# Input scale of the rounded product on VectorE in place of ScalarE, with a new order on every engine

## The chip, the cores and the metric

The kernel runs on one core of a Trainium2 chip. TensorE (PE), VectorE (DVE), ScalarE (ACT) and the DMA queues of SyncE (SP) work side by side, each through its own list of instructions in a fixed order, and wait for each other only through semaphores. The metric is the device time of one execution in microseconds (us), lower is better.

## The reference

A small two-layer network over 8 sequences of 512 tokens with 128 channels. Every block is followed by a layer norm of the block's sum with its input:

```python
x = layernorm(x + scan_block(x))      # projections, conv + silu, softplus/sigmoid gates, linear recurrence, W_out
x = layernorm(x + rounded_product(x)) # the block that the change touches
x = layernorm(x + attention(x))       # softmax of -0.5 * squared distance of q and k, over 8 sequences
x = layernorm(x + channel_mix(x))     # sigmoid(xr W_r) * (relu(xk W_k)^2 W_v)
```

The rounded product rounds its input to an 8-bit float and multiplies:

```python
x_q  = clip(x / input_scale, -448, 448)
x_dq = x_q.astype(float8_e4m3fn).astype(x.dtype) * input_scale
out  = einsum('bsi,oi->bso', x_dq, weight_fp8 * weight_scale) + bias
```

## The kernel before

Activations lie with channels on the 128 partitions. The 4096 tokens are cut into 8 chunks of 512 (64 positions of all 8 sequences), and each chunk goes through all four blocks, so that late work of early chunks runs beside early work of late chunks. The recurrence and the shift by one token in the last block tie each chunk to the one before.

What is a loop over chunks elsewhere is here a list of steps per engine. `pipeline(...)` takes, for each step, a tuple with the place of every chunk in that engine's order, sorts all places and issues the steps in that order. Nothing is decided on the chip: an engine that waits in one step holds everything behind it. The PSUM banks of TensorE's results come from a string `BANKS` (7 banks in rotation by that string).

The steps that matter here, with the lines of the profile:

- **DVE, scan block:** `gate_conv` (L807), `gate_input` (L814, L816), `scan` (L824 to L831), `carry` (L837, L840), `skip` (L847, twice), `gate_z` (L855). `gate_z(c)` releases PE's `out_proj(c)`.
- **Norm of a block n:** PE product, ACT `square` (L637), PE `var`, ACT `inv_std` (L648 and L650, logarithm and exponential), then DVE `norm` (L859, L890, L925, L958). For the first chunks of each block the inverse deviation is made for 128 columns and spread over the partitions by two DMAs of SP.
- **Rounded product:** DVE `norm1` (L859) writes `x1`. ACT `rescale` (L660) writes `xs = x1 * inv_scale`, with `inv_scale` one value per partition. DVE `round_a` to `round_e` (L865, L869, L873, L877, L881) round `xs` by an exponent-dependent step, PE `ffn` multiplies, DVE `sum2` (L885) adds `x1`.
- **Attention:** PE `queries`, `keys`, `values`, `scores`; ACT keeps them (L665, L666, L671, L672, L676); DVE `logits` (L895), `row_least` (L900, L902), ACT `softmax_exp` (L681), DVE `normalise` (L907 to L911), PE `turn`, ACT `keep_turned` (L685), PE `attend`, DVE `sum3` (L916).
- **Last block:** DVE `norm3`, `difference`, `mix_k`, `mix_r` (L925 to L944), ACT `relu_squared` (L689, L691) and `gate_sigmoid` (L696), DVE `gate_values` (L950), `sum4` (L954), PE `centre4` and `var4`, ACT `inv_std4`, DVE `norm4` (L958), SP `store`.
- **ACT's function tables:** softplus (L556), sigmoid (L558), silu (L554) and logarithm with exponential (L560) are four sets; each change of set is an `ACT_TABLE_LOAD`. So their number follows from ACT's order. `rescale` needs no set of its own.

The change touches `pipeline`, `rescale` and the tables of places of SP, PE, ACT and DVE.

Of the kernel before, what the change touches and what calls it, by code (L numbers as in the profile page):

```python
# [5 lines left out]
ALU = mybir.AluOpType  # L6
ACT = mybir.ActivationFunctionType
# [22 lines left out]
CHUNKS = TOKENS // CHUNK  # L30
# [38 lines left out]
def build(nc, x_t, w_in_t, vectors, weights, gate_rows, scales, constants, out_t):  # L69
    with ExitStack() as ctx:  # L70
# [32 lines left out]
        inv_scale = sb("inv_scale", [P, 1])  # L103
# [40 lines left out]
        x1 = xk = tiles(xconv, 0)  # L144
        xs = v = k_act = tiles(xconv, 1)
# [71 lines left out]
        def pipeline(*work):  # L217

            turns = [(place, n, CHUNKS - len(places) + i) for n, (_, places) in enumerate(work)
                     for i, place in enumerate(places) if place is not None]  # L220
            for _, n, c in sorted(turns):
                work[n][0](c)
# [3 lines left out]
        def _(sp):  # L226
# [65 lines left out]
        def _(pe):  # L292
            def mm(out, lhs_t, rhs, first=True, last=True, open_group=False):
# [3 lines left out]
            BANKS = ("012345601256346340125634012564012356140235614025614025614325613256121025602560435601356201432614"  # L297
                 "3213450146521620613546302164021365216450312450362463426053426153421632162316302560365046")
# [218 lines left out]
            def centre4(c):  # L517
# [3 lines left out]
            pipeline((turn_rows, (0,)), (fold, (2,)), (convolve_x, (None, None, 6, 14, 19, None, None, None)),  # L521
                     (project, (1, 3, None, None, None, 5, 7, 9)), (project_z, (15, 20, 24, 30, 33, 34, 38, 41)),
                     (prepare, (4,)), (dt_product, (12, 13, 17, 18, 26, 28, 31, 39)),
                     (gate_means, (8, 10, 11, 16, 22, 23, 27, 42)), (out_proj, (21, 29, 32, 36, 40, 45, 49, 82)),
                     (var1, (25, 35, 37, 43, 47, 48, 51, 85)), (ffn, (44, 50, 52, 57, 61, 66, 81, 96)),
                     (var2, (46, 53, 58, 60, 65, 79, 84, 100)), (queries, (55, 62, 67, 71, 77, 91, 92, 110)),
                     (keys, (54, 63, 69, 72, 74, 89, 104, 115)), (values, (56, 64, 70, 75, 88, 98, 99, 116)),
                     (scores, (59, 68, 73, 78, 93, 107, 122, 125)), (turn, (76, 83, 90, 97, 108, 119, 126, 134)),
                     (attend, (80, 87, 95, 102, 111, 124, 128, 140)), (var3, (86, 94, 103, 112, 123, 130, 135, 147)),
                     (mix_keys, (101, 114, 117, 127, 138, 144, 150, 155)),  # L530
                     (mix_gate, (106, 109, 118, 133, 142, 145, 151, 156)),
                     (mix_values, (105, 120, 131, 136, 143, 148, 154, 158)),
                     (centre4, (113, 129, 137, 139, 149, 153, 159, 160)),
                     (var4, (121, 132, 141, 146, 152, 157, 161, 162)))
# [3 lines left out]
        def _(act):  # L538
# [154 lines left out]
            def gate_sigmoid(c):  # L693
# [4 lines left out]
            pipeline((keep_x, (0, 1, None, None, None, 2, 6, 8)), (keep_z, (17, 24, 30, 39, 42, 43, 50, 51)),  # L698
                     (conv_silu, (3, 4, 5, 15, 22, 23, 25, 29)), (steps, (10, 12, 18, 20, 32, 35, 40, 48)),
                     (sigmoid_gates, (7, 9, 13, 16, 27, 28, 33, 52)), (sigmoids, (11, 14, 19, 21, 34, 37, 47, 49)),  # L700
                     (square1, (26, 36, 41, 46, 56, 58, 63, 97)), (inv_std1, (31, 44, 45, 54, 60, 61, 66, 100)),
                     (rescale, (38, 53, 57, 62, 64, 72, 74, 103)), (square2, (55, 65, 68, 73, 76, 83, 93, 113)),
                     (inv_std2, (59, 67, 71, 75, 79, 92, 101, 115)),
                     (keep_queries, (70, 77, 80, 84, 91, 107, 110, 126)),
                     (keep_keys, (69, 78, 82, 87, 88, 108, 120, 132)),
                     (keep_values, (81, 86, 95, 99, 114, 118, 121, 139)),
                     (softmax_exp, (85, 90, 94, 106, 119, 130, 136, 142)),
                     (keep_turned, (89, 98, 105, 112, 123, 133, 140, 149)),
                     (square3, (96, 104, 111, 125, 128, 141, 146, 155)),
                     (inv_std3, (102, 109, 117, 127, 137, 145, 150, 160)),  # L710
                     (relu_squared, (116, 129, 138, 143, 153, 157, 162, 166)),
                     (gate_sigmoid, (122, 124, 134, 148, 156, 158, 165, 167)),
                     (square4, (131, 144, 151, 152, 161, 164, 169, 170)),
                     (inv_std4, (135, 147, 154, 159, 163, 168, 171, 172)))
# [3 lines left out]
        def _(dve):  # L718
# [237 lines left out]
            def norm4(c):  # L956
# [3 lines left out]
            pipeline((keep_rows, (0,)), (keep_folds, (2,)), (prepare, (5,)), (prepare_late, (6,)),  # L960
                     (convolve, (1, 3, None, None, None, 4, 7, 8)), (gate_conv, (9, 10, 17, 21, 31, 33, 45, 94)),
                     (gate_input, (11, 13, 20, 24, 34, 37, 48, 97)), (scan, (12, 15, 22, 26, 36, 41, 51, 101)),
                     (carry, (14, 18, 25, 28, 39, 43, 55, 104)), (skip, (16, 23, 27, 32, 42, 47, 58, 107)),
                     (gate_z, (19, 29, 30, 40, 44, 53, 60, 114)), (norm1, (35, 49, 57, 67, 69, 82, 83, 124)),
                     (round_a, (38, 59, 62, 72, 79, 87, 105, 127)), (round_b, (46, 61, 64, 74, 81, 89, 108, 128)),
# [58 lines left out]
```

## Time and profile before

| | |
|---|---|
| median of 3 runs | 220.15 us (219.76 to 220.23) |
| profiled execution | 219.72 us, of which the span of instructions 217.9 us |
| TensorE's granted clock | 0.998 of full speed over the span |
| table loads on ACT | 35 |
| `rescale` | 8 instructions on ACT |

The span runs from the first to the last instruction; the 1.8 us outside it are start and end of the execution. A matmul of 128 x 512 fp32 shows as two MATMUL instructions. "Busy" of DVE and ACT is the union of their instructions' durations; neighbouring instructions overlap by about 0.1 us, so an instruction holds its engine for a little less than the duration in its row. The distance between two starts tells how long.

### The profile page before, as it was taken

The page shows a single profiled execution, that of the slowest core. Times are in us where ns is not written, and L with a number is a line of the kernel's source. Part 1 is how long each engine was busy: PE and PEld are TensorE (multiplying, and loading weights), DVE is VectorE, ACT ScalarE, POOL GpSimd, SP SyncE. Part 2 cuts the span into 40 slices and gives each one's busy share as a digit, 9 for nine tenths or more (in the row PEclk, how much of TensorE's full clock was granted, in tenths as well). Part 3 has the DMA queues.
Part 4 walks back from the last instruction along what each step waited for, and adds up shares of the span by engine and source line. Part 5 has one row for each costly group of instructions (what it writes and reads, how often), then busy time and mean ns, then how long its engine had stood idle before and what let it go on. Part 6 is the DMA issues. An engine that isn't in the chain of part 4 may idle for free.

```text
span 217.9 us, 4306 instructions
## 1 busy us (share of the span) xinstructions
PE 203.8 (94%) x1653; PEld 100.6 (46%) x1658; DVE 189.0 (87%) x332; ACT 186.9 (86%) x315; POOL 0.2 (0%) x4
## 2 busy tenths in 40 slices
PE   7999999999999999999899799899999979999981
PEld 7474444444443444333334465546846554443330
DVE  1699999999999999989999999977887687998762
ACT  2558689969989999999989789569989999999984
POOL 0000000000000000000000000000000000000000
PEclk9999999999999999999999999999999999999999
DMA  6930015132003530020052321010212004104253
GB/s 187 363 132 0 3 36 160 34 93 72 0 0 99 153 88 3 0 83 14 3 146 60 89 57 45 3 49 3 64 36 51 33 23 99 52 11 136 75 224 135
DMA packets 16220, 15.86 MB, mean 73 GB/s; under 512 B 1316, under 2 KB 12216, under 8 KB 16200
## 3 DMA queue, kind: packets, MB, share of 16 engines
q1 hardware_dynamic: 15384, 15.25, 22.9%
q10 hardware_dynamic: 816, 0.34, 0.6%
q8 instruction: 13, 0.21, 0.4%
q14 instruction: 7, 0.06, 0.1%
HBM read 13.41 MB, written 2.17 MB: 72 GB/s over the span
## 4 chain that ended last, share of the span: by engine, by line
PE 50%; ACT 21%; DVE 21%; DMA 4%; issue 2%; SPq 0%; ACTq 0%
PE psum L294 50%; ACT L558 3%; ACT silu_z L648 3%; ACT silu_z L650 3%; ACT L560 2%; DVE decay L877 2%; DVE xconv L873 2%; DMA const<-constants 2%; DVE c_gate L885 2%; ACT silu_z L637 2%; DMA silu_z<-norm_rows_kept 2%; ACT xconv L691 2%; DVE xconv L859 2%; DVE state L855 2%; ACT state L696 2%
## 5 line engine op out<-in xcount | busy, mean ns | idle before, releaser
L294 PE MATMUL psum<-xconv,comb 128*128 128x512 f32 x64 | 28.9, 599 | 0.0
L294 PE MATMUL psum<-xT,w_in 128*128 128x512 f32 (+1 forms) x56 | 25.1, 576 | 0.0
L294 PE MATMUL psum<-silu_z,mean_w 128*32 128x128 f32 (+1 forms) x190 | 20.6, 324 | 1.6 <-ACT silu_z L637 1.3
L802 DVE SCALAR_TENSOR_TENSOR state<-xp,vec,state 128x512 f32<-128x512 f32 x30 | 20.2, 744 | 1.2 <-ACT state L587 1.2
L294 PE MATMUL psum<-xT,decay 128*128 128x512 f32 x48 | 21.3, 594 | 0.0
L831 DVE TENSOR_TENSOR_SCAN state<-decay,state 128x1024 f32<-128x1024 f32 x8 | 18.3, 2292 | 0.3
L294 PEld LDWEIGHTS psum<-xconv,comb 128*128 128x128 f32 x64 | 11.8, 190 | 14.2 <-issue 14.2
L294 PE MATMUL psum<-xconv,w 128*128 128x512 f32 x32 | 16.8, 611 | 0.2 <-DVE xconv L939 0.2
L294 PE MATMUL psum<-c_gate,w 128*128 128x512 f32 x32 | 16.5, 617 | 0.5 <-DVE c_gate L890 0.4
L558 ACT ACT_TABLE_LOAD x13 | 16.7, 1283 | 0.2
L648 ACT ACTIVATE silu_z<-psum,eps 128x128 f32<-128x128 f32 (+1 forms) x32 | 15.1, 472 | 1.6 <-PE psum L294 1.3
L294 PE MATMUL psum<-state,w 128*128 128x512 f32 x32 | 15.3, 601 | 0.8 <-ACT decay L614 0.5
L294 PE MATMUL psum<-decay,w 128*128 128x512 bf16 (+1 forms) x35 | 13.9, 486 | 1.4 <-ACT silu_z L648 0.6
L294 PEld LDWEIGHTS psum<-xT,w_in 128*128 128x128 f32 x56 | 9.9, 190 | 10.7 <-issue 10.7
L294 PEld LDWEIGHTS psum<-xT,decay 128*128 128x128 f32 x48 | 9.0, 188 | 11.7 <-issue 11.7
L650 ACT ACTIVATE silu_z<-silu_z 128x128 f32<-128x128 f32 (+1 forms) x32 | 13.4, 420 | 1.0
L294 PEld LDWEIGHTS psum<-silu_z,mean_w 128*32 128x32 f32 (+1 forms) x190 | 6.8, 117 | 15.2 <-issue 7.3
L614 ACT ACTIVATE decay<-psum,vec 128x512 f32<-128x512 f32 x16 | 10.3, 685 | 1.2 <-PE psum L294 1.1
L950 DVE SCALAR_TENSOR_TENSOR state<-state,psum 128x512 f32<-128x512 f32 x8 | 5.5, 687 | 6.6 <-PE psum L294 3.4
L847 DVE SCALAR_TENSOR_TENSOR state<-xconv,four_d,state 128x512 f32<-128x512 f32 x16 | 11.2, 741 | 0.0
L637 ACT ACTIVATE silu_z<-psum 128x512 f32<-128x512 f32 x16 | 9.3, 586 | 1.6 <-PE psum L294 1.5
L586 ACT ACTIVATE xp<-psum 128x512 f32<-128x512 f32 x10 | 6.1, 607 | 5.2 <-PE psum L294 5.1
(121 smaller groups left out, 408.6 us busy)
## 6 DMA issues: line engine op xcount, KB each, us to landing
silu_z<-norm_rows_kept SPq DMA_DIRECT2D x21, 256.0 KB, 3.3
b_gate<-gate_rows_kept SPq DMA_DIRECT2D x8, 256.0 KB, 3.4
c_gate<-gate_rows_kept SPq DMA_DIRECT2D x8, 256.0 KB, 4.0
out_t<-c_gate SPq DMA_DIRECT2D x8, 256.0 KB, 2.1
xT<-x_t SPq DMA_DIRECT2D x1, 1536.0 KB, 9.1
w<-weights SPq DMA_DIRECT2D x1, 576.0 KB, 8.8
w<-weights SPq DMA_DIRECT2D x1, 512.0 KB, 4.8
norm_rows_kept<-silu_z SPq DMA_DIRECT2D x21, 2.0 KB
```

The source lines that it names most:

```text
L294: return nc.tensor.matmul(out, lhs_t, rhs, start=first, stop=last, skip_group_check=open_group)
L558: nc.scalar.preload_act_table(ACT.Sigmoid)
L560: nc.scalar.preload_act_table_set("natural_log_exp_and_others")
L586: nc.scalar.activation(here[:, h, :, HALO:], in_chunk(source), ACT.Copy).then_inc(xp_kept, 1)
L614: nc.scalar.activation(decay[:, c, h, :], psum_of("dt", c, h), ACT.Softplus, bias=vec[:, V_B_DT + h:V_B_DT + h + 1]).then_inc(dt_sum, 1)
L637: nc.scalar.activation(sq[c], source, ACT.Square).then_inc(sq_done[n], 1)
L648: nc.scalar.activation(out, var, ACT.Ln, bias=eps[:, 0:1]).then_inc(var_read[n], 1)
L650: nc.scalar.activation(out, out, ACT.Exp, scale=-0.5).then_inc(rstd_done[n], 1)
L802: stt(out=part, in0=xp[:, at % 2, h, :, tap:tap + SPAN], scalar=vec[:, col:col + 1], in1=part, op0=ALU.mult, op1=ALU.add).then_inc(after, 1)
L831: nc.vector.tensor_tensor_scan(flat, decay[:, c, :, :].rearrange("p h n -> p (h n)"), flat, 0.0, ALU.mult, ALU.subtract).then_inc(scan_don ...
L847: last = stt(out=g, in0=xconv[:, c, h, :], scalar=four_d[:, h:h + 1], in1=g, op0=ALU.mult, op1=ALU.add)
L950: stt(out=y4[c], in0=r[c], scalar=1.0, in1=psum_of("fv", c), op0=ALU.add, op1=ALU.mult).then_inc(rv_done, 1)
```

## The change

`rescale` leaves ACT's list and enters DVE's, between `norm1` and `round_a` of the same chunk. On DVE it is a `tensor_scalar` multiply whose scalar is the per-partition operand `inv_scale`. Data, buffers and semaphores are the same. All places of SP, PE, ACT and DVE, and the string of banks, are new.

```diff
-            turns = [(place, n, CHUNKS - len(places) + i) for n, (_, places) in enumerate(work)
+            turns = [(place, n, max(CHUNKS - len(places), 0) + i) for n, (_, places) in enumerate(work)
...
-            def rescale(c):
-                if c == 0:
-                    act.wait_ge(late_made, 1)
-                act.wait_ge(x1_done, c + 1)
-                nc.scalar.activation(xs[c], x1[c], ACT.Identity, scale=inv_scale[:, 0:1]).then_inc(xs_done, 1)
...
+            def rescale(c):
+                if c == 0:
+                    dve.wait_ge(late_made, 1)
+                dve.wait_ge(x1_done, c + 1)
+                ts(xs[c], x1[c], inv_scale[:, 0:1], None, ALU.mult).then_inc(xs_done, 1)
...
-                     (norm4, (172, 193, 195, 202, 205, 206, 207, 208)))
+                     (norm4, (191, 203, 207, 212, 213, 214, 215, 216)))
```

The first pair of lines changes nothing: no list of places is longer than 8. Of the tables only `norm4`'s line on DVE is shown.

The order printed for three places. Names in a row: output<-inputs, then the output's shape. `xconv` holds `x1` and `xs`, `decay` holds the rounding's steps, `state` the scan, `psum` a bank of TensorE's result.

DVE where the first `rescale` comes in, before (L859 is `norm1(0)`, L865 is `round_a(0)`; `rescale(0)` was on ACT):

```order
L859 TENSOR_TENSOR xconv<-psum,silu_z 128x512
L824 TENSOR_TENSOR entering<-decay,carried 128x16
L826 TENSOR_TENSOR state<-state,entering 128x16
L828 MEMSET decay 128x16
L831 SCALAR_TENSOR_TENSOR state<-decay,state 128x1024
L814 SCALAR_TENSOR_TENSOR state<-decay,state 128x1024
L816 TENSOR_SCALAR decay<-decay 128x1024
L865 TENSOR_SCALAR decay<-xconv 128x512
```

The same place in the changed kernel (L852 is `norm1`, L860 `rescale`, L864 `round_a`, L807 `gate_input(6)`):

```order
L852 TENSOR_TENSOR xconv<-psum,silu_z 128x512
L840 SCALAR_TENSOR_TENSOR state<-xconv,four_d,state 128x512 x4
L848 TENSOR_TENSOR state<-state,silu_z 128x1024
L860 TENSOR_SCALAR xconv<-xconv,inv_scale 128x512
L848 TENSOR_TENSOR state<-state,silu_z 128x1024
L864 TENSOR_SCALAR decay<-xconv 128x512
L807 SCALAR_TENSOR_TENSOR state<-decay,state 128x1024
L809 TENSOR_SCALAR decay<-decay 128x1024
L852 TENSOR_TENSOR xconv<-psum,silu_z 128x512
L868 TENSOR_SCALAR decay<-decay 128x512
L860 TENSOR_SCALAR xconv<-xconv,inv_scale 128x512
L872 SCALAR_TENSOR_TENSOR xconv<-decay,xconv 128x512
```

There is always another instruction between a `norm1` and its `rescale`; two `rescale` and one more `gate_z` (L848) now stand ahead of `gate_input(6)` or right behind it.

DVE ahead of `gate_z(7)`, the last of the scan block, before (L869 to L881 round chunk 6, L895 to L902 are `logits(1)` and `row_least(1)`, L855 is `gate_z(7)`):

```order
L869 TENSOR_SCALAR decay<-decay 128x512
L895 TENSOR_TENSOR xconv<-psum,mask 128x128
L900 TENSOR_REDUCE least<-xconv 128x4
L902 TENSOR_TENSOR xconv<-xconv,least 128x128
L873 SCALAR_TENSOR_TENSOR xconv<-decay,xconv 128x512
L877 SCALAR_TENSOR_TENSOR decay<-decay,xconv 128x512
L881 TENSOR_SCALAR decay<-decay 128x512
L855 TENSOR_TENSOR state<-state,silu_z 128x1024
```

And in the changed kernel (L848 is `gate_z(7)`):

```order
L868 TENSOR_SCALAR decay<-decay 128x512
L872 SCALAR_TENSOR_TENSOR xconv<-decay,xconv 128x512
L840 SCALAR_TENSOR_TENSOR state<-xconv,four_d,state 128x512 x2
L876 SCALAR_TENSOR_TENSOR decay<-decay,xconv 128x512
L880 TENSOR_SCALAR decay<-decay 128x512
L848 TENSOR_TENSOR state<-state,silu_z 128x1024
L894 TENSOR_TENSOR xconv<-psum,mask 128x128
L899 TENSOR_REDUCE least<-xconv 128x4
L901 TENSOR_TENSOR xconv<-xconv,least 128x128
```

`logits(1)` and `row_least(1)` moved behind `gate_z(7)`. Apart from them and from seven `rescale` ahead of it, the steps in front of `gate_z(7)` are the same ones in another order.

ACT around the gates of the last chunk, before (L556 and L614 are `steps(7)`, L558 and L629 `sigmoids(7)`, L595 is `keep_z`):

```order
L556 ACT_TABLE_LOAD
L614 ACTIVATE decay<-psum,vec 128x512 x2
L558 ACT_TABLE_LOAD
L629 ACTIVATE decay<-decay 128x512 x2
L554 ACT_TABLE_LOAD
L595 ACTIVATE silu_z<-psum 128x512 x4
```

And in the changed kernel:

```order
L595 ACTIVATE silu_z<-psum 128x512 x4
L560 ACT_TABLE_LOAD
L648 ACTIVATE silu_z<-psum,eps 128x128
L650 ACTIVATE silu_z<-silu_z 128x128
L637 ACTIVATE silu_z<-psum 128x512
L637 ACTIVATE silu_z<-c_gate 128x512
L648 ACTIVATE silu_z<-psum,eps 128x128
L650 ACTIVATE silu_z<-silu_z 128x128
L648 ACTIVATE silu_z<-psum,eps 128x512
L650 ACTIVATE silu_z<-silu_z 128x512
L558 ACT_TABLE_LOAD
L629 ACTIVATE decay<-decay 128x512 x2
```

`sigmoids(7)` left its place behind `steps(7)` and stands among the norms, with a table of its own before it and the logarithm's again behind it. Over the whole list ACT has 37 table loads where it had 35.

## Rows read from the trace of the kernel before

**Rows 1.** The page, part 1: busy us (share of the span) xinstructions

```profile
PE 203.8 (94%) x1653; PEld 100.6 (46%) x1658; DVE 189.0 (87%) x332; ACT 186.9 (86%) x315; POOL 0.2 (0%) x4
```

**Rows 2.** Stretches of the span: busy us of each engine in each

```profile
core 0: us, PE busy (x) PEld busy (x) DVE busy (x) ACT busy (x) POOL busy (x), PEclk, DMA share, GB/s
5.50:92.00 86.50, 86.49 (x339) 39.62 (x340) 82.41 (x125) 73.75 (x113) 0.00 (x0) 1.00 0.25 77
92.00:141.80 49.80, 44.78 (x510) 22.24 (x512) 48.24 (x88) 43.73 (x79) 0.00 (x0) 1.00 0.19 55
141.80:158.80 17.00, 16.95 (x245) 10.36 (x247) 13.77 (x36) 14.27 (x30) 0.00 (x0) 1.00 0.16 45
158.80:217.90 59.10, 51.34 (x544) 24.49 (x542) 43.79 (x81) 53.90 (x94) 0.00 (x0) 0.99 0.25 78
```

**Rows 3.** The chain in order of time: start us, us held, what

```profile
95.49 1.24 DVE state L814
...
114.80 0.34 DVE decay L869
...
138.10 0.21 DVE xconv L895
...
138.95 0.61 DVE xconv L873
...
141.79 12.92 PE psum L294 x174
...
158.78 0.70 ACT silu_z L648
```

**Rows 4.** Waits of DVE from 6 to 141.8 us: total, times, longest

```profile
DVE state L802 <- ACT state L587: 1.2, 2, 0.8
DVE state L814 <- ACT decay L629: 0.9, 1, 0.9
DVE state L807 <- DMA c_gate<-gate_rows_kept: 0.7, 2, 0.3
```

**Rows 5.** Groups by line on ACT: busy us, mean ns

```profile
L660 ACT ACTIVATE xconv<-xconv,inv_scale 128x512 f32<-128x512 f32 x8 | 5.7, 715 | 0.4 <-DVE xconv L859 0.4
L558 ACT ACT_TABLE_LOAD x13 | 16.7, 1283 | 0.2
```

**Rows 6.** Groups by line on DVE, shapes apart: busy us, mean ns

```profile
L869 DVE TENSOR_SCALAR decay<-decay 128x512 f32<-128x512 f32 x8 | 3.4, 422 | 0.0
L847 DVE SCALAR_TENSOR_TENSOR state<-xconv,four_d,state 128x512 f32<-128x512 f32 x16 | 11.2, 741 | 0.0
L873 DVE SCALAR_TENSOR_TENSOR xconv<-decay,xconv 128x512 f32<-128x512 f32 x8 | 5.5, 685 | 0.0
L775 DVE TENSOR_SCALAR w<-w,both_scales 128x128 f32<-128x128 f32 x1 | 0.3, 285 | 0.0
L767 DVE TENSOR_SCALAR w<-w 128x128 f32<-128x128 f32 x1 | 0.2, 216 | 0.0
```

**Rows 7.** Timeline of ACT around one `rescale`: start us, us

```profile
107.57 0.71 ACT L660 ACTIVATE xconv<-xconv,inv_scale 128x512 f32<-128x512 f32 x1
108.19 0.58 ACT L637 ACTIVATE silu_z<-psum 128x512 f32<-128x512 f32 x1
```

**Rows 8.** Timeline of DVE at `gate_input(6)`: start us, us, [idle before]

```profile
95.49 1.23 DVE L814 SCALAR_TENSOR_TENSOR state<-decay,state 128x1024 f32<-128x1024 f32 x1 [0.88 <-ACT decay L629]
```

**Rows 9.** Longest wait of DVE from 141.8 to 158.8 us

```profile
DVE state L916 <- PE psum L294: 2.4, 2, 2.0
```

**Rows 10.** Waits of PE from 92 to 141.8 us, the longest three

```profile
PE psum L294 <- ACT silu_z L637: 1.3, 3, 0.8
PE psum L294 <- ACT silu_z L648: 0.6, 1, 0.6
PE psum L294 <- ACT decay L614: 0.5, 1, 0.5
```

**Rows 11.** Waits of ACT from 158.8 us to the end

```profile
ACT silu_z L648 <- PE psum L294: 1.0, 2, 0.7
ACT silu_z L637 <- PE psum L294: 0.5, 1, 0.5
```

**Rows 12.** Timeline near the end, PE's `mix_values(7)` and DVE

```profile
207.18 1.12 PE L294 MATMUL psum<-xconv,w 128*128 128x512 f32 x2
...
208.68 0.68 DVE L950 SCALAR_TENSOR_TENSOR state<-state,psum 128x512 f32<-128x512 f32 x1
```

More of the change, by code:

```diff
@@ L519, in centre4 @@
                 mm(take(("cen", c), out_done, c + 1), centre, y4[c]).then_inc(cen_ready, 1)
[L521 to L534, printed above, removed]
@@ new lines, in _ @@
+            pipeline((turn_rows, (0,)), (fold, (3,)), (convolve_x, (None, None, 8, 13, 19, None, None, None)),
+                     (project, (1, 2, None, None, None, 5, 6, 7)), (project_z, (15, 20, 23, 30, 32, 34, 41, 42)),
+                     (prepare, (4,)), (dt_product, (10, 12, 16, 17, 26, 27, 31, 39)),
+                     (gate_means, (9, 11, 14, 18, 21, 24, 29, 36)), (out_proj, (22, 28, 33, 37, 40, 44, 48, 82)),
+                     (var1, (25, 35, 38, 43, 47, 49, 51, 86)), (ffn, (45, 50, 54, 58, 60, 66, 81, 96)),
+                     (var2, (46, 53, 56, 61, 65, 79, 83, 100)), (queries, (55, 62, 67, 72, 76, 91, 93, 115)),
+                     (keys, (52, 63, 68, 71, 77, 90, 104, 116)), (values, (57, 64, 69, 75, 92, 94, 99, 124)),
+                     (scores, (59, 70, 73, 80, 87, 107, 114, 122)), (turn, (74, 84, 89, 98, 106, 118, 125, 133)),
+                     (attend, (78, 88, 95, 101, 111, 126, 129, 136)), (var3, (85, 97, 105, 110, 117, 130, 134, 143)),
+                     (mix_keys, (102, 113, 121, 128, 139, 144, 147, 154)),
+                     (mix_gate, (103, 109, 120, 131, 140, 146, 151, 155)),
+                     (mix_values, (108, 119, 132, 135, 145, 148, 156, 158)),
+                     (centre4, (112, 123, 137, 142, 149, 152, 159, 160)),
+                     (var4, (127, 138, 141, 150, 153, 157, 161, 162)))
@@ L696, in gate_sigmoid @@
                 nc.scalar.activation(r[c], psum_of("fr", c), ACT.Tanh, scale=0.5).then_inc(r_done, 1)
[L698 to L714, printed above, removed]
@@ new lines, in _ @@
+            pipeline((keep_x, (0, 1, None, None, None, 2, 3, 5)), (keep_z, (16, 23, 29, 38, 40, 41, 50, 51)),
+                     (conv_silu, (4, 6, 12, 15, 22, 25, 26, 27)), (steps, (8, 11, 17, 20, 32, 34, 39, 48)),
+                     (sigmoid_gates, (7, 10, 14, 19, 24, 30, 36, 43)), (sigmoids, (9, 13, 18, 21, 33, 35, 47, 57)),
+                     (square1, (28, 37, 42, 45, 49, 53, 58, 90)), (inv_std1, (31, 44, 46, 52, 56, 59, 68, 94)),
+                     (square2, (54, 60, 63, 67, 70, 77, 88, 105)), (inv_std2, (55, 61, 65, 69, 74, 86, 91, 108)),
+                     (keep_queries, (64, 71, 75, 80, 84, 100, 101, 123)),
+                     (keep_keys, (62, 72, 76, 79, 85, 98, 116, 122)),
+                     (keep_values, (66, 73, 82, 83, 103, 110, 113, 131)),
+                     (softmax_exp, (78, 87, 92, 95, 99, 118, 127, 130)),
+                     (keep_turned, (81, 93, 97, 106, 115, 126, 133, 140)),
+                     (square3, (89, 102, 107, 109, 120, 135, 138, 142)),
+                     (inv_std3, (96, 104, 112, 117, 129, 137, 141, 151)),
+                     (relu_squared, (111, 119, 128, 136, 145, 149, 154, 158)),
+                     (gate_sigmoid, (114, 121, 125, 139, 147, 150, 157, 159)),
+                     (square4, (124, 132, 143, 148, 152, 156, 161, 162)),
+                     (inv_std4, (134, 144, 146, 153, 155, 160, 163, 164)))
@@ new lines, in _ @@
+            pipeline((rescale, (46, 52, 63, 72, 77, 85, 104, 134)), (keep_rows, (0,)), (keep_folds, (2,)),
+                     (prepare, (3,)), (prepare_late, (8,)), (convolve, (1, 4, None, None, None, 5, 6, 7)),
+                     (gate_conv, (9, 12, 17, 23, 30, 34, 41, 90)), (gate_input, (10, 14, 19, 25, 33, 36, 49, 106)),
+                     (scan, (11, 16, 21, 27, 35, 38, 54, 109)), (carry, (13, 18, 24, 29, 37, 40, 58, 112)),
+                     (skip, (15, 20, 28, 31, 43, 44, 60, 116)), (gate_z, (22, 26, 32, 39, 45, 47, 62, 119)),
+                     (norm1, (42, 50, 61, 67, 69, 80, 102, 131)), (round_a, (48, 56, 65, 78, 82, 94, 113, 136)),
+                     (round_b, (51, 64, 68, 81, 86, 96, 114, 137)), (round_c, (53, 66, 70, 84, 88, 98, 115, 139)),
+                     (round_d, (55, 71, 74, 87, 92, 99, 117, 141)), (round_e, (57, 73, 79, 89, 93, 100, 118, 142)),
+                     (sum2, (59, 76, 83, 91, 97, 107, 122, 145)), (norm2, (75, 95, 101, 108, 111, 129, 132, 151)),
+                     (logits, (103, 120, 124, 125, 135, 159, 164, 174)),
+                     (row_least, (105, 121, 127, 128, 138, 160, 166, 175)),
+                     (normalise, (110, 126, 130, 140, 143, 165, 173, 177)),
+                     (sum3, (123, 133, 144, 150, 158, 178, 179, 185)),
+                     (norm3, (146, 152, 161, 168, 182, 188, 193, 202)),
+                     (difference, (147, 153, 162, 170, 183, 190, 195, 204)),
+                     (mix_k, (148, 157, 163, 176, 184, 192, 196, 205)),
+                     (mix_r, (149, 154, 167, 172, 186, 194, 198, 206)),
+                     (gate_values, (155, 169, 180, 187, 197, 200, 208, 210)),
+                     (sum4, (156, 171, 181, 189, 199, 201, 209, 211)),
+                     (norm4, (191, 203, 207, 212, 213, 214, 215, 216)))
```

43 lines of the change are left out of this document (12 added, 31 removed).

## Prediction

> **What bounds the kernel now.** I read the busy shares first, then the chain of waits, then the stretches between the points where the chain changes engine, and last the waits inside each stretch. The shares name no clear bound: PE 203.8, DVE 189.0 and ACT 186.9 us of a span of 217.9 [rows 1]. The stretches do [rows 2], and their limits are where the chain passes from one engine to another [rows 3]. Up to 92 us PE is never idle (86.49 of 86.50 us). From about 95 to 141.8 us the chain runs through DVE, which is busy 48.24 of 49.80 us, with ACT at 43.73 and PE at 44.78. It ends with `gate_z(7)`, for which PE's `out_proj(7)` waits. From 141.8 to 158.8 us PE is busy 16.95 of 17.00 us; the stretch ends when `var2(7)` gives ACT its `inv_std2(7)` (L648). From there to the end the chain runs mostly through ACT, busy 53.90 of 59.10 us. All eight `rescale` start before 151 us, so none lies in that last stretch. The change therefore takes work from ACT where ACT does not set the end, and gives it to DVE, where seven of eight pieces fall ahead of `gate_z(7)`, the end of the stretch that DVE sets.
>
> **What a rescale costs on DVE.** No row shows this instruction at this size. Without a per-partition scalar the same shape takes 422 ns [rows 6] and holds DVE for 0.34 us [rows 3]. The per-partition scalar adds 56 ns where two otherwise alike rows differ by it (741 against 685), and 69 ns in the small pair (285 against 216) [rows 6]. So I take 422 + 60 = 0.48 us, holding DVE 0.40 us. The bounds: 0.34 us if the scalar is free, and 0.66 us if the instruction is as slow as the two-tensor form with such a scalar (741 ns, less the overlap of 0.08 that the 422 and 0.34 show).
> What speaks for the fast form: without the scalar, 422 ns for 512 elements against 216 for 128 is 0.54 ns for each further element, and 422 against the 685 of the two-tensor row at 512 shows that such a form is there [rows 6]. The Trainium skill, "VectorE: DVE Perf Modes", section on the perf-mode tier table, says the same as a rule: an fp32 `tensor_scalar` within SBUF handles two elements a cycle where a two-tensor instruction handles one. By that rule the sum below stands; the rows of this trace agree (422 against 685).
>
> **DVE up to gate_z(7).** The steps ahead of it are the old ones, plus seven `rescale`, less `logits(1)` and `row_least(1)`, which moved behind. That is 7 x 0.40 = +2.8 us, less the 0.85 us between the starts 138.10 and 138.95 that the three instructions hold [rows 3]: +1.95 us. DVE has little idle time to hide it in. From 6 to 141.8 us its waits are 1.2 us for the first chunks' taps, 0.9 us for `sigmoids(6)` (L629) and 0.7 us for two DMAs of the gates [rows 4]. The one that matters is L629. DVE was ready for `gate_input(6)` at 95.49 - 0.88 = 94.61 us [rows 8]. Ahead of that step it now has one `rescale` (+0.40) and one more `gate_z` (L848 in the new order, 1.14), less a `round_b` (-0.34): ready at 95.8. ACT's work ahead of `sigmoids(6)` changes by one table load (+1.3, from 1283 ns [rows 5]), a small gate step (+0.2) and `rescale(0)` (-0.6): +0.9, so its result comes at about 96.4. DVE starts 0.9 us later than before, and from there to `gate_z(7)` it has 0.8 us more to do (the 1.95 less the 1.2 already counted). `gate_z(7)` ends **1.7 us** later. If the waits for ACT fall away it is 1.4; if nothing is saved, 2.0.
>
> **ACT.** It loses 8 x 0.61 = 4.9 us (by the starts 107.57 and 108.19 [rows 7]) and gains two table loads, 2 x 1.28 = 2.6 us [rows 5]: net -2.3 us. All of that lies ahead of `inv_std2(7)`; behind it the list has ten table loads before and after, and one `softmax_exp` less, -0.2 us. So the last stretch gets 0.2 us shorter.
> The Trainium skill, "ScalarE: Activation LUTs", section on table sets, puts a table load at about 2.7 us. By that figure the two added loads (an estimate of 5.4 us from that page) would outweigh the eight removed instructions and ACT would end with 0.5 us more work; this trace disagrees, with 1283 ns [rows 5], and the measurement decides.
>
> **PE from out_proj(7) to var2(7).** The steps from the one to the other are the same in number and kind, about 17 us [rows 2]: 0. DVE has to supply `ffn(7)` and `sum2(7)` meanwhile, and there it gets 2.5 us more to do: `rescale(7)`, the two moved steps, and `row_least(4)` and `normalise(4)`, which are new there. They meet a wait of 2.4 us for PE [rows 9], so I take 0, with up to +1.0 if part of them falls on the other side of that wait.
>
> **The end.** `mix_values(7)` is done at 207.18 + 1.12 = 208.30 us, but DVE takes it up (L950) at 208.68 [rows 12], because a `norm4` that waits for a DMA stands ahead of it. In the new order that `norm4` has place 212, behind it: -0.4 us.
>
> **Sum.** +1.7 + 0 - 0.2 - 0.4 = +1.1 us. The profiled execution took 219.72 us, so 220.8; the median of the runs lies 0.43 us above it, and on that scale the forecast is 220.15 + 1.1, about **221.2 us**. Its own range: from 1.4 - 0.6 - 0.4 (a little from PE's waits) to 2.0 + 1.0 - 0.2, that is +0.4 to +2.8, 220.5 to 223.0.
>
> **Rivals.**
> *Faster, by the round trip that is gone.* Each chunk went DVE, ACT, DVE; now it stays on DVE, and ACT has 7 x 0.61 = 4.3 us more room in the stretch to 158.8. PE waits there 2.4 us for ACT in its three longest waits [rows 10]. For it: PE is at 94% and its waits are what a better order can remove. Against it: the chain shows DVE without a break there, and no DVE step waited for `rescale` [rows 4], so the round trip itself cost nothing. It decides if DVE reaches `gate_z(7)` no later than before, that is if the waits of rows 4 (2.8 us) go and pay for 1.95. Then 0 - 0.6 from the rest, and 1.5 us of ACT's waits behind 158.8 us [rows 11] with it: down to -2.1, typically -1.3, 218.9 us.
> *Slower, by the slow form.* If the per-partition scalar costs DVE the fast form, seven pieces at 0.66 instead of 0.40 add 1.8: +2.9 us, 223.1 us. For it: 285 ns is also what the small one would take at half the rate, 216 + 128 x 0.54 [rows 6]. Against it: the two-tensor pair shows +56 for the scalar alone, which explains 285 as well.
> *Slower, by stalls in the new order.* Every engine's list is fixed, so a piece that comes late holds all behind it. DVE is ahead of nobody in the stretch to 141.8: the norms of block 2 come 2 to 4 us later in its list, while PE's places for the products that read them are about the same. If PE and ACT then idle in turn, twice the computed lateness arrives: +3.5 us, 223.7 us.
> *Nothing to be seen.* The gains of 0.6 at the end and 1.4 or less at `gate_z(7)`, with part of it absorbed by PE's 5.0 us of idle time in that stretch: within 0.4 us, 220.2 us.
>
> **Chances.** The forecast 0.30, stalls 0.13, slow form 0.07 (slower together 0.50), nothing to be seen 0.17, the faster case 0.33. A measurement of this kernel can tell about 0.2% (0.44 us) from no change. The range for 8 in 10 takes in the faster case to -2.2 and the slower ones to +4.2: 217.9 to 224.4 us. Both signs hold most of the chance, so the forecast's own range, 220.5 to 223.0, stands beside it.
>
> **What would show it.** `rescale` on DVE at 480 ns (422 to 490 right, 690 or more the slow form). `gate_z(7)` ending about 1.7 us later than 141.7; `inv_std2(7)` starting about 1.7 us later than 158.78 and the rest of the span a little under 59.1 us. The table loads at 1283 ns, 37 of them. It is wrong if `gate_z(7)` comes no later (the DVE step failed), if the stretch between the two points is not 17 us (the PE step), or if the last stretch shrinks by over 1 us (the ACT step).

## The result, and the profile after

The changed kernel takes 222.78 us (median of 4 runs, 222.61 to 223.10) where the kernel before takes 220.06 beside it: ratio 1.0121, 95% interval 1.0081 to 1.0161, about +2.7 us. The profiled execution took 222.82 us with a span of 221.0, which is 3.1 us more than the 217.9 of before. So it is slower, as forecast, and the median lies inside the forecast's own range, but the loss is more than twice the +1.1 us of the sum, and nearer to the rival "stalls in the new order" (+3.5) than to the forecast.

The page's busy shares of the changed kernel, which answer [rows 1]:

```profile
PE 203.3 (92%) x1653; PEld 101.0 (46%) x1658; DVE 192.6 (87%) x340; ACT 186.4 (84%) x309; POOL 0.2 (0%) x4
```

DVE has 3.6 us more work, 8 x 0.478 = 3.8 us of it the eight `rescale`. ACT has 0.5 us less: eight instructions went and two table loads came, 3.1 us less by their durations, but ACT's neighbours overlap by 15.6 us in total where it was 18.1. PE's work is the same and its share falls, because the span grew around it.

Stretches of the changed kernel between the same events as in [rows 2]; the columns are those of that group:

```profile
5.50:92.00 86.50, 86.30 (x346) 39.79 (x346) 82.03 (x124) 74.22 (x113) 0.00 (x0) 1.00 0.25 77
92.00:144.78 52.78, 44.18 (x504) 22.56 (x506) 51.09 (x93) 43.14 (x75) 0.00 (x0) 1.00 0.18 52
144.78:161.88 17.10, 16.90 (x246) 10.67 (x248) 15.19 (x42) 13.87 (x28) 0.00 (x0) 1.00 0.13 33
161.88:221.00 59.12, 51.69 (x544) 24.08 (x542) 43.47 (x78) 53.84 (x93) 0.00 (x0) 1.00 0.25 82
```

The second stretch is 2.98 us longer (52.78 against 49.80), the third 0.10, the last 0.02. All of the loss falls ahead of `out_proj(7)`, in the stretch that DVE set before. PE stands idle there for 8.6 us, where it was 5.0.

The chain of waits of the changed kernel, in order of time, at the places of [rows 3]:

```profile
59.81 45.83 PE psum L294 x192
105.64 0.05 issue
105.69 0.61 PE psum L294 x2
106.33 0.75 DVE c_gate L884
107.08 1.32 DVE state L840 x2
...
143.33 0.17 issue
143.50 1.23 DVE state L848
144.78 3.71 PE psum L294 x8
```

`gate_z(7)` (L848) starts at 143.50 instead of 140.52 us. The chain now runs through PE alone from 59.81 us to the end of `ffn(0)` at 106.30 and reaches DVE only there, at `sum2(0)` (L884); before, it was on DVE from 95.49 us on [rows 3]. The timeline of DVE shows it from the other side; below it is the same `sum2(0)` in the kernel before:

```profile
104.16 1.23 DVE L833 SCALAR_TENSOR_TENSOR state<-c_gate,state 128x1024 f32<-128x1024 f32 x1
106.33 0.75 DVE L884 SCALAR_TENSOR_TENSOR c_gate<-psum,centred_bias,xconv 128x512 f32<-128x512 f32 x1 [0.94 <-PE psum L294]
```

```profile
104.61 0.74 DVE L885 SCALAR_TENSOR_TENSOR c_gate<-psum,centred_bias,xconv 128x512 f32<-128x512 f32 x1
```

DVE waits 0.94 us for `ffn(0)`, which PE now issues behind `out_proj(5)`; in the old list it stood ahead of it. `sum2(0)` starts 1.72 us later than before. DVE alone would have been 0.78 later; PE's list sets the rest. So DVE sets the time from 106.3 us on, and not from 95.

DVE's waits from 6 to 143.5 us in the changed kernel, which answer [rows 4], and below them PE's from 92 to 144.8 us, which answer [rows 10]:

```profile
DVE state L795 <- ACT state L587: 1.6, 2, 1.2
DVE c_gate L884 <- PE psum L294: 0.9, 1, 0.9
DVE state L807 <- ACT decay L629: 0.6, 1, 0.6
```

```profile
PE psum L294 <- DVE decay L880: 3.9, 4, 1.3
PE psum L294 <- ACT silu_z L637: 2.4, 2, 1.5
PE psum L294 <- DVE state L848: 1.2, 2, 0.9
PE psum L294 <- DVE xconv L910: 0.6, 1, 0.6
PE psum L294 <- DVE c_gate L889: 0.4, 1, 0.4
```

PE's longest waits are now for DVE: for `round_e` (L880, the end of the rounding that `rescale` stands in front of) and for `gate_z`. In the old order the three longest were for ACT.

The groups by line of the changed kernel that answer [rows 5] and [rows 6]:

```profile
L860 DVE TENSOR_SCALAR xconv<-xconv,inv_scale 128x512 f32<-128x512 f32 x8 | 3.8, 478 | 0.0
L868 DVE TENSOR_SCALAR decay<-decay 128x512 f32<-128x512 f32 x8 | 3.4, 420 | 0.1
L558 ACT ACT_TABLE_LOAD x13 | 16.7, 1283 | 0.2
```

`rescale` takes 478 ns, 58 more than the same shape without the per-partition scalar. A table load takes 1283 ns.

### The profile page after: what moved, and what is told of

The parts are those of the page before. It is cut to its first block, busy times and chain, and to the rows that moved or that the text cites. A ratio compares the mean times of both kernels' runs of the same rounds, so it can differ in the third digit from the quotient of the medians.

```text
span 221.0 us, 4308 instructions
## 1 busy us (share of the span) xinstructions
PE 203.3 (92%) x1653; PEld 101.0 (46%) x1658; DVE 192.6 (87%) x340; ACT 186.4 (84%) x309; POOL 0.2 (0%) x4
## 4 chain that ended last, share of the span: by engine, by line
PE 50%; DVE 25%; ACT 21%; DMA 2%; issue 2%; ACTq 0%; DVEq 0%
PE psum L294 50%; ACT silu_z L650 3%; ACT silu_z L648 3%; ACT L560 2%; ACT L558 2%; DVE c_gate L884 2%; ACT silu_z L637 2%; DMA const<-constants 2%; DVE decay L876 2%; DVE xconv L872 2%; ACT xconv L685 2%; DVE c_gate L889 2%; ACT state L690 2%; DVE xconv L852 1%; ACT decay L683 1%
## 5 line engine op out<-in xcount | busy, mean ns | idle before, releaser
L294 PE MATMUL psum<-xT,w_in 128*128 128x512 f32 (+1 forms) x56 | 24.5, 574 | 0.0
L558 ACT ACT_TABLE_LOAD x13 | 16.7, 1283 | 0.2
L294 PE MATMUL psum<-state,w 128*128 128x512 f32 x32 | 15.6, 608 | 1.2 <-DVE state L848 1.2
L294 PE MATMUL psum<-c_gate,w 128*128 128x512 f32 x32 | 15.8, 605 | 0.4 <-DVE c_gate L889 0.4
L560 ACT ACT_TABLE_LOAD x9 | 11.5, 1283 | 0.2
L614 ACT ACTIVATE decay<-psum,vec 128x512 f32<-128x512 f32 x16 | 10.2, 684 | 1.4 <-PE psum L294 1.3
L949 DVE SCALAR_TENSOR_TENSOR state<-state,psum 128x512 f32<-128x512 f32 x8 | 5.5, 685 | 6.0 <-PE psum L294 4.4
```

Of the source, the lines that this page charges most:

```text
L294: return nc.tensor.matmul(out, lhs_t, rhs, start=first, stop=last, skip_group_check=open_group)
L558: nc.scalar.preload_act_table(ACT.Sigmoid)
L560: nc.scalar.preload_act_table_set("natural_log_exp_and_others")
L614: nc.scalar.activation(decay[:, c, h, :], psum_of("dt", c, h), ACT.Softplus, bias=vec[:, V_B_DT + h:V_B_DT + h + 1]).then_inc(dt_sum, 1)
L949: stt(out=y4[c], in0=r[c], scalar=1.0, in1=psum_of("fv", c), op0=ALU.add, op1=ALU.mult).then_inc(rv_done, 1)
```

## The experiments

Two points in each trace are enough to read the runs: the start of `gate_input(6)` on DVE and the start of `gate_z(7)`. The distance between them repeats well: 45.03 us in the kernel before, 44.99 and 44.98 in two kernels with the same DVE list there (old_tail and old_no_rescale). The first point alone does not: it lies between 95.42 and 96.11 in kernels with the same list up to it, since DVE's wait for the first chunks (L802) is 1.2 us in one execution and 2.0 in another.

| kernel | order | rescale | `gate_input(6)` to `gate_z(7)` | ratio to before |
|---|---|---|---|---|
| before | old | ACT | 45.03 | 1 |
| old_no_rescale | old | none | 44.98 | 0.9996 |
| old_order_dve | old | DVE | 47.38 | 1.0103 |
| old_twice | old | DVE, twice | 49.85 | 1.0213 |
| new_no_rescale | new | none | 45.74 | 1.0052 |
| new_act | new | ACT | 47.26 | 1.0120 |
| changed kernel | new | DVE | 47.25 | 1.0121 |

**Old order, rescale on DVE (old_order_dve).** The move without the new order:

```diff
-                     (rescale, (38, 53, 57, 62, 64, 72, 74, 103)), (square2, ...
+            pipeline((rescale, (36.5, 50.5, 58.5, 68.5, 70.5, 84.5, 84.6, 125.5)), (keep_rows, (0,)), ...
```

The first line is ACT's, the second DVE's, where each `rescale` now stands right behind its `norm1` or one step later.

> The order before, with rescale taken off ScalarE and put on VectorE one or two steps behind its norm1; nothing else moved. Theory A (VectorE's time up to gate_z(7) sets the end): all seven pieces of 0.40 us lie ahead of gate_z(7) and nothing leaves its place, so +2.8 us less up to 0.3 that the wait for ScalarE absorbs: about +2.5, 222.6 us. Theory B (the new order costs, the move itself does not): within 0.5 us of 220.1.

Measured 221.92 us against 219.83, ratio 1.0103 (1.0082 to 1.0125), +2.1 to +2.3 us. The stretch is 2.35 us longer, for six pieces that lie in it at 0.40 us each (2.40). The seventh lies ahead of `gate_input(6)`, where the wait for ACT's `sigmoids(6)` shrank from 0.88 to 0.63 us and paid for most of it.

**Old order, no rescale (old_no_rescale).** `round_a` and `round_c` read `x1` directly; the scaling is left out. The first of the two edits:

```diff
-                dve.wait_ge(xs_done, c + 1)
-                ts(step8[c].bitcast(I32), xs[c].bitcast(I32), ...
+                dve.wait_ge(x1_done, c + 1)
+                ts(step8[c].bitcast(I32), x1[c].bitcast(I32), ...
```

> The kernel before without rescale: the input scale is left out and the rounding reads x1 itself. Theory A: on ScalarE the rescale lay beside VectorE's chain and cost nothing: -0.4 to 0. Theory B (the round trip over ScalarE delayed the kernel before): -1 us or more, since both the 4.9 us on ScalarE and the hops go.

Measured 219.53 us, ratio 0.9996 (0.9981 to 1.0011). On ACT, in the old order, `rescale` cost nothing: neither its 4.9 us of ACT nor the round trip DVE, ACT, DVE lay on the path.

**New order, no rescale (new_no_rescale).** The same edit in the changed kernel.

> The changed kernel without rescale: the input scale is left out and the rounding reads x1 itself, order otherwise that of the changed kernel. Theory A: seven pieces of 0.40 us leave the chain ahead of gate_z(7): -2.5 us against the changed kernel, 220.3 us, gate_z(7) ending near 142.2. Theory B (the new order, not the work on VectorE): at most -1, 221.8 or more.

Measured 221.28 us, ratio 1.0052 (1.0032 to 1.0072), about +1.2 us (+1.45 by the medians; the runs lie between 220.39 and 221.38). The new order costs time by itself, even with nothing of `rescale` on any engine. Taking it out shortened the stretch by only 1.51 us, though six pieces are worth 2.4. A part of the difference is in DVE's waits from 92 to 144 us:

```profile
DVE c_gate L878 <- PE psum L294: 1.2, 1, 1.2
DVE state L807 <- ACT decay L629: 0.3, 1, 0.3
```

The wait for `ffn(0)` is 1.2 us instead of 0.9, because nothing was taken off PE's list ahead of it, and a second wait for PE takes 0.13. Another 0.34 us comes from three more pairs of neighbours with the longer distance that the last section shows (22 where the changed kernel has 19).

**New order, ffn(0) ahead of out_proj(5) again (new_ffn_first).** One swap on PE, and the two banks in step with it:

```diff
-                      ... (out_proj, (22, 28, 33, 37, 40, 44, 48, 82)),
+                      ... (out_proj, (22, 28, 33, 37, 40, 45, 48, 82)),
-                      ... (ffn, (45, 50, 54, 58, 60, 66, 81, 96)),
+                      ... (ffn, (44, 50, 54, 58, 60, 66, 81, 96)),
```

> The changed kernel with one pair of TensorE's steps swapped back, ffn(0) ahead of out_proj(5), each with the bank it had. Theory A with the wait of 0.94 us that VectorE's sum2(0) shows for ffn(0): the wait goes and gate_z(7) ends 0.9 us earlier, 221.9 us. Theory B (VectorE has its backlog anyway, or out_proj(5) comes late for the norm that needs it): within 0.4 us of 222.8.

Measured 222.39 us, ratio 1.0122 (1.0102 to 1.0141): no gain. The stretch is 47.12 instead of 47.25 us. The wait for `ffn(0)` went: `sum2(0)` starts at 105.00 us without one. But two waits came behind it:

```profile
116.91 0.69 DVE L852 TENSOR_TENSOR xconv<-psum,silu_z 128x512 f32<-128x512 f32 x1 [0.31 <-ACT silu_z L650]
118.67 0.75 DVE L884 SCALAR_TENSOR_TENSOR c_gate<-psum,centred_bias,xconv 128x512 f32<-128x512 f32 x1 [0.40 <-PE psum L294]
```

The first is `norm1(5)`, whose product `out_proj(5)` is the step that the swap moved back; the second is `sum2(2)`, waiting for `ffn(2)`. Removing the one wait that I could name did not give its price back.

**New order, rescale on ACT (new_act).** DVE's list without `rescale`, and the eight pieces on ACT at places 44.5 to 96.5 behind each `norm1`:

```diff
+                     (rescale, (44.5, 48.5, 55.5, 57.5, 58.5, 61.5, 78.5, 96.5)),
```

> The new order with rescale back on ScalarE, each right after the ScalarE step that follows its norm1 in time, so all of the 4.9 us is on ScalarE. Theory A (the piece on VectorE costs, wherever it is): like the changed kernel without rescale, +1.5 against the kernel before, 221.3 us. Rival (in the new order ScalarE has two more table loads and no room for rescale): 222.5 or more.

Measured 222.65 us, ratio 1.0120 (1.0082 to 1.0157), the same as the changed kernel, though DVE has 3.8 us less to do. DVE's waits from 92 to 145 us took its place:

```profile
DVE c_gate L885 <- PE psum L294: 1.7, 3, 1.0
DVE xconv L859 <- ACT silu_z L650: 1.0, 1, 1.0
DVE state L814 <- ACT decay L629: 0.5, 1, 0.5
```

So in the new order a microsecond taken from DVE does not come out as one: the engines idle in turn. Nor is ACT free there: with DVE's list the same as in new_no_rescale, `rescale` on ACT lengthens the stretch from 45.74 to 47.26 us, where in the old order it cost nothing.

**Old order, rescale issued twice (old_twice).** The first copy goes to a spare buffer.

```diff
+                ts(extra[:, c % 2, :], x1[c], inv_scale[:, 0:1], None, ALU.mult)
                 ts(xs[c], x1[c], inv_scale[:, 0:1], None, ALU.mult).then_inc(xs_done, 1)
```

> The order before with rescale on VectorE and each rescale issued twice, the first time into a buffer that nobody reads. Theory A (every piece on VectorE between gate_input(6) and gate_z(7) lies on the path): six more pieces of 0.40 us there, +2.4 on top of the +2.1 of the single one, 224.3 us; gate_z(7) starts near 145.3. Theory B (the single one cost so much by its place or by its wait for norm1, not by its time): at most +1 more, 222.9.

Measured 224.71 us, ratio 1.0213 (1.0172 to 1.0254), 2.4 us above the single one's ratio. `gate_z(7)` starts at 145.35, as expected to 0.05 us. The cost of DVE's work in the old order is a straight line: 44.98, 47.38, 49.85 us for none, one and two.

**Old order, gate_z(5) on GpSimd (old_pool_z5).** The opposite test: 1.14 us taken off DVE.

```diff
+            pool.wait_ge(z_done, 12)
+            pool.wait_ge(skip_done, 6)
+            nc.gpsimd.tensor_tensor(g, g, silu_z[:, 5, :, :], ALU.mult).then_inc(pool_y, 1)
```

> The kernel before with one step taken off VectorE inside the stretch that it sets: gate_z(5) on GpSimd, which is idle. Theory A (VectorE's time between gate_input(6) and gate_z(7) sets the end): -1.1 us, 218.8, less what TensorE loses because out_proj(5) gets its input later. Theory B (TensorE, or a port shared by the two engines, gives it back): no change or slower.

Measured 220.51 us, ratio 1.0036 (1.0004 to 1.0067): no gain. GpSimd's timeline, and below it DVE's, at that place:

```profile
94.76 2.35 POOL L726 TENSOR_TENSOR state<-state,silu_z 128x1024 f32<-128x1024 f32 x1 [94.31 <-DVE state L859]
```

```profile
95.67 2.53 DVE L826 SCALAR_TENSOR_TENSOR state<-decay,state 128x1024 f32<-128x1024 f32 x1 [1.06 <-ACT decay L633]
```

`gate_input(6)` took 2.53 us where it takes 1.23 [rows 8]. It ends 1.09 us after GpSimd's instruction does (94.76 + 2.35 = 97.11), so it did next to nothing until then, and what was saved was lost.

**Old order, norm4(3) behind mix 7 (old_tail).** The prediction's last term alone:

```diff
-                     (norm4, (172, 193, 195, 202, 205, 206, 207, 208)))
+                     (norm4, (172, 193, 195, 204.5, 205, 206, 207, 208)))
```

> The kernel before with one norm4 (chunk 3) moved behind sum4 of the last chunk on VectorE, as the changed kernel has it. My term for the end says -0.4 us; the rival is that the last ScalarE steps set the end and nothing changes (-0.1 to +0.1).

Measured 219.97 us, ratio 1.0013 (0.9984 to 1.0042): nothing that can be told.

**logits(1) and row_least(1) behind gate_z(7), in the old order (old_logits_late, old_dve_logits_late).** The prediction's credit of 0.85 us alone, with `rescale` on ACT and on DVE:

```diff
-                     (logits, (100, 109, 116, 120, 133, 155, 162, 168)),
-                     (row_least, (102, 110, 118, 125, 139, 156, 163, 169)),
+                     (logits, (100, 114.2, 116, 120, 133, 155, 162, 168)),
+                     (row_least, (102, 114.4, 118, 125, 139, 156, 163, 169)),
```

> The kernel before, with logits(1) and row_least(1) moved in VectorE's list from their places ahead of gate_z(7) to right behind it; nothing else. Theory A (all that stands on DVE ahead of gate_z(7) is on the path to the end, piece by piece, and what stands behind it is covered by DVE's wait of 2.4 us for PE): gate_z(7) starts 0.85 us earlier than 140.52, at 139.7; inv_std2(7) starts at 157.9, span 217.1, and the time falls by 0.85 us, about 219.0 where the kernel before takes 219.8. Rival B (what was moved is missed later: softmax_exp(1) and turn(1) come late on ScalarE and hold its list, or DVE's wait for PE no longer covers it): gate_z(7) earlier by the same 0.85, but the stretch from there to inv_std2(7) longer than 18.4 us, and the time within 0.3 us of the kernel before.

> The order of the kernel before with all eight rescale on VectorE between norm1 and round_a, as in the run old_order_dve, and besides logits(1) and row_least(1) right behind gate_z(7). This is the change as the prediction's sum had it, +2.8 less 0.85, without the rest of the new order. Theory A: gate_z(7) at 142.88 - 0.85 = 142.0, span 219.2, time 0.85 under the 221.9 of old_order_dve, about 221.1, +1.2 to +1.3 over the kernel before. Rival B (the moved pieces are missed later): about 221.9. If A holds, the rest of the new order (its other moves on all engines) accounts for the further 1.5 us of the changed kernel.

Measured 222.68 us, ratio 1.0154 (1.0119 to 1.0189), and 225.41 us, ratio 1.0267 (1.0250 to 1.0284): 3.4 and 3.6 us worse than the same kernels without the move. On DVE both did what the sum says: the stretches are 44.27 us (0.76 less) and 46.65 (0.73 less). But `gate_z(7)` no longer set the end. PE's timeline in old_logits_late, and the stretches behind it (the columns of [rows 2]):

```profile
141.28 0.48 PE L294 MATMUL psum<-silu_z,mean_w 128*32 128x128 f32 x8 [2.44 <-DVE xconv L895]
141.69 2.08 PE L294 MATMUL psum<-state,xconv 128*128 128x128 f32 x8
143.55 1.49 PE L294 MATMUL psum<-decay,w 128*128 128x512 bf16 x3
```

```profile
138.83:141.28 2.45, 0.01 (x2) 0.03 (x2) 2.38 (x5) 0.00 (x0) 0.00 (x0) 1.00 0.00 0
141.28:144.80 3.52, 3.52 (x19) 2.60 (x20) 1.42 (x6) 2.03 (x5) 0.00 (x0) 0.53 0.02 5
144.80:149.00 4.20, 4.20 (x42) 1.93 (x41) 3.03 (x9) 3.13 (x7) 0.00 (x0) 0.98 0.28 63
```

PE's statistics stand ahead of `out_proj(7)` in its list, and they waited 2.44 us for `logits(1)` (L895), whose reading frees the bank. ACT's `softmax_exp(1)` waited 4.28 us for `row_least(1)`. `out_proj(7)` began at 144.83 instead of 141.79 us. Two steps of little work had readers that held whole lists behind them; the chain of waits goes through PE's. What I had put down beforehand fell in size: neither the 0.85 us nor "nothing", but a loss four times as large as the credit. Rival B had named the kind of cause (missed later), but not PE's bank.

**The same with the readers moved along (old_least_late).** `logits(1)` keeps its place, and only `row_least(1)` goes behind `gate_z(7)`, with its reader on ACT and `normalise(1)` behind it:

```diff
-                     (softmax_exp, (85, 90, 94, 106, 119, 130, 136, 142)),
+                     (softmax_exp, (85, 92.5, 94, 106, 119, 130, 136, 142)),
-                     (row_least, (102, 110, 118, 125, 139, 156, 163, 169)),
-                     (normalise, (106, 115, 121, 130, 146, 157, 165, 170)),
+                     (row_least, (102, 114.4, 118, 125, 139, 156, 163, 169)),
+                     (normalise, (106, 117.5, 121, 130, 146, 157, 165, 170)),
```

> The kernel before with rescale on ScalarE, in which the readers move with what is moved. The run old_logits_late lost because two others stood and waited: PE's statistics ahead of out_proj(7) waited 2.44 us for logits(1), which frees their bank, and ScalarE's softmax_exp(1) 4.28 us for row_least(1). Here logits(1) keeps its place, only row_least(1) goes behind gate_z(7) on VectorE (0.57 us), softmax_exp(1) goes behind inv_std2(5) on ScalarE, and normalise(1) behind sum2(6) on VectorE. Theory A (VectorE's steps ahead of gate_z(7) are worth their full time, once nobody waits for what was moved): gate_z(7) at 139.95, inv_std2(7) at 158.2, span 217.3, time 0.5 to 0.6 us under the kernel before, ratio about 0.9975. Rival B (the gain is taken back between gate_z(7) and inv_std2(7) by another wait, of sum2(6) for the square or of PE for turn(1)): gate_z(7) at 139.95 but inv_std2(7) at 158.8 or later, ratio 1.000 or over.

Measured 219.37 us against 219.64, ratio 0.9983 (0.9969 to 0.9996). `gate_z(7)` starts at 139.81 us, 0.71 earlier, and `inv_std2(7)` at 158.52, 0.26 earlier: about a third of what came off the stretch ahead of `gate_z(7)` arrives. This is the only kernel here that is measurably faster than the one before, by 0.3 to 0.4 us, at the edge of what can be measured.

**New order, table load saved (new_ffn_sig).** new_ffn_first with `sigmoids(7)` right behind `steps(7)`:

```diff
-                     ... (sigmoids, (9, 13, 18, 21, 33, 35, 47, 57)),
+                     ... (sigmoids, (9, 13, 18, 21, 33, 35, 47, 48.2)),
```

> The changed kernel with ffn(0) ahead of out_proj(5) on PE again (with the two banks' places in PSUM in step), and with sigmoids(7) on ScalarE right behind steps(7), so that one table load of the list falls away (36 in place of 37). Theory A (ScalarE is not what holds the stretch to gate_z(7); DVE is): within 0.4 us of the run new_ffn_first, that is 222.0 to 222.6. Rival C (part of the new order's price is ScalarE, which gives DVE its norms' factors late because of the moved sigmoids and the extra table load): the wait of norm1 for L650 (0.3 us) goes and gate_z(7) starts 1.0 to 1.3 us earlier than 143.06; time about 221.2.

Measured 222.77 us, ratio 1.0153 (1.0127 to 1.0180): no gain from a table load less. The stretch is 47.39 us. DVE's wait for ACT's factor went, but a longer one for the DMAs that spread another factor stands in its place, in DVE's waits from 92 to 144 us:

```profile
DVE xconv L852 <- DMA silu_z<-norm_rows_kept: 0.8, 1, 0.8
DVE c_gate L884 <- PE psum L294: 0.2, 1, 0.2
```

## Why the prediction was right and wrong

**The cost of a rescale was right.** 478 ns for the forecast 480, and it holds DVE for 0.40 us, by the starts of these two rows:

```profile
114.45 0.48 DVE L860 TENSOR_SCALAR xconv<-xconv,inv_scale 128x512 f32<-128x512 f32 x1
114.85 0.28 DVE L880 TENSOR_SCALAR decay<-decay 128x512 bf16<-128x512 bf16 x1
```

Six pieces lengthened the old order's stretch by 2.35 us, six more by 2.47. The rival "slow form" (741 ns) is out. The Trainium skill, "VectorE: DVE Perf Modes", section on the perf-mode tier table, gives fp32 `tensor_scalar` in SBUF two elements a cycle; the 478 ns agree, against 743 for the two-tensor form at the same size.

**That ACT's relief is worth nothing was right for the old order.** old_no_rescale shows it directly (0.9996). In the new order, for which it was forecast, new_act against new_no_rescale shows 1.5 us for the same eight pieces on ACT. The rival "round trip gone" falls with it: DVE never waited for `rescale`, and the largest of the waits that were to pay for it (1.2 of 2.8 us, for the first chunks) is there in every kernel (1.6 us in the changed one).

**The step that failed is "DVE up to gate_z(7)".** It was forecast as +1.7 us: 0.9 up to `gate_input(6)` and 0.8 from there on. It measured +2.98: +0.76 and **+2.22**. The first part is near its forecast, but that point scatters by 0.7 us between executions of the same list, and 0.3 us of the 0.76 is a longer wait for the first chunks (1.6 against 1.2 us, rounded); so it supports little. The second part is firm and is 1.4 us larger. The sum counted DVE's own work and gave nothing to waits behind `gate_input(6)`; it took DVE as the engine that sets the time from 95 us on, where in the changed kernel PE does so up to 106.3 us. Of the 1.4 us, 0.94 is the wait for `ffn(0)`. Another 0.46 comes from the distances between starts: where an instruction follows its own input's producer on DVE, the start comes 0.11 us later than otherwise (the last section has rows), and the new list has 19 such pairs in this stretch, where the old one has 15 beside the two inside the moved steps. Together that is 1.40 us.

That the measured time lies inside the forecast's range is luck. The range allowed DVE's term 2.0 us at most, and it took 2.98; the room came from +1.0 for PE's stretch, which was not used.

**But the wait for ffn(0) is a symptom, not the cause.** Up to `ffn(0)` the changed kernel follows PE's list, and the sum looked at DVE and ACT alone there. Putting `ffn(0)` back removed the wait, but gave 0.13 us of the stretch, since `out_proj(5)` then comes later. In new_no_rescale the wait for `ffn(0)` stays, and in new_act and new_ffn_sig there are others, for PE, for ACT or for a DMA. What is shown is this: the new order costs 1.2 us with no `rescale` at all, and 2.6 to 2.7 with it on either engine. With `rescale` on DVE its 2.7 is less than the two prices added (1.2 + 2.1). Which of the order's many moves makes it tight was not settled. I tried two, and neither did.

**The credit of 0.85 us is right in place and wrong in what it rests on.** The prediction took `logits(1)` and `row_least(1)` as free behind `gate_z(7)`. By themselves they are not, as the two runs show: +3.4 and +3.6 us. In the changed kernel the distance from `gate_z(7)` to `inv_std2(7)` is 18.38 us against 18.26, so there the other engines' lists fit the later place. The credit holds only together with moves that I did not look at.

**ACT's part and the end, -0.6 us together, did not come.** ACT's work fell by 0.5 us over the whole span where the prediction had 2.3. The last stretch, from the start of `inv_std2(7)`, is 59.12 us before and after. DVE's `mix` of chunk 7 (L949) no longer waits for a `norm4`:

```profile
210.55 1.07 PE L294 MATMUL psum<-xconv,w 128*128 128x512 f32 x2
...
211.73 0.69 DVE L949 SCALAR_TENSOR_TENSOR state<-state,psum 128x512 f32<-128x512 f32 x1 [0.35 <-PE psum L294]
```

It follows `inv_std2(7)` by 49.85 us where it was 49.90 (208.68 - 158.78). PE's product itself ends 49.74 us behind `inv_std2(7)` (210.55 + 1.07 = 211.62), where it was 49.52 (208.30), and DVE started 0.11 us after its end; that ate the gain. old_tail shows no gain in the old order either (1.0013, with an interval that leaves 0.35 us at most). A wait removed at the end is worth the time until the next releaser and no more.

**PE from out_proj(7) to var2(7) was right**: 17.10 us for a forecast change of 0, [rows 2] has 17.00.

**The rivals.** "Stalls in the new order" named what happened, engines idling in turn, and put it at +3.5 us with a chance of 0.13. The measured +2.7 lies between it and the forecast. A list set anew on all engines deserved more chance for that case, and a forecast whose waits were not all zero.

## What to carry to other kernels

Where one engine sets the end of a stretch and every list is fixed, its work adds up one to one: 0.40 us for each instruction moved onto it, and nothing back for the engine relieved. Before a step is moved later, look for who waits for it in the other engines' lists, and for what else it frees (a bank of PSUM); a credit of 0.85 us became a loss of 3.4. When many places change at once, take a range for waits that the old trace cannot show, since a sum of one engine's durations takes them all as zero.

## What the hardware showed beyond the expected

**A GpSimd instruction stopped a DVE instruction.** Both read two tensors in SBUF; DVE's took 2.53 us instead of 1.23 and ended 1.09 us after GpSimd's. The Trainium skill, "SBUF — State Buffer", section "Who interferes with whom", says that a VectorE instruction with two SBUF inputs contends with a GpSimd instruction that reads SBUF, that the ports they share are taken as an exclusive lock, and that the order of issue decides who waits. This trace agrees: GpSimd started at 94.76, DVE at 95.67 us.

**A wait of PE cost more than its length.** In old_logits_late PE stood idle for 2.44 us at full granted clock. Behind it the clock was 0.53 from 141.28 to 144.80 us, the level of 1.2 GHz, and was back at 0.98 from there. At that level `attend` took 2.08 us and three bf16 products 1.49, where old_least_late has them at full clock:

```profile
139.21 1.16 PE L294 MATMUL psum<-state,xconv 128*128 128x128 f32 x8
140.21 0.81 PE L294 MATMUL psum<-decay,w 128*128 128x512 bf16 x3
```

That is 1.6 us on top of the wait. In old_dve_logits_late, behind a wait of the same 2.44 us, `attend` still took 1.16 us; there the granted clock was 0.74 from 143.60 to 147.00 us and 0.72 from there to 150.00. The Trainium skill, "TensorE: Matmul & The Clock Gate", section "HAM oscillation — how this bites in real kernels", describes a kernel whose products start at the lower rate after each wait for data; the rows of old_logits_late agree.

**A DVE instruction that reads its predecessor's output starts about 0.1 us later.** In this kernel it also waits for a semaphore that its predecessor sets; the runs do not tell the two apart. In the changed kernel's timeline of DVE, neighbours belong to different chunks:

```profile
112.65 0.68 DVE L852 TENSOR_TENSOR xconv<-psum,silu_z 128x512 f32<-128x512 f32 x1
113.25 0.68 DVE L872 SCALAR_TENSOR_TENSOR xconv<-decay,xconv 128x512 f32<-128x512 f32 x1
113.85 0.68 DVE L876 SCALAR_TENSOR_TENSOR decay<-decay,xconv 128x512 bf16<-128x512 f32 x1
```

The starts are 0.60 us apart. In the kernel before, the same L873 and L877 of one chunk, one right behind the other, start 0.72 us apart:

```profile
138.86 0.69 DVE L873 SCALAR_TENSOR_TENSOR xconv<-decay,xconv 128x512 f32<-128x512 f32 x1
139.58 0.69 DVE L877 SCALAR_TENSOR_TENSOR decay<-decay,xconv 128x512 bf16<-128x512 f32 x1
```
